# Two graph attention layers on one core: node order by blocks of eight, unpacking in halves, and 3.75 converts per chunk

## The edit

Node `b*1024 + p*8 + k` now lies on partition p in tile 8b + k, where it was node `t*128 + p`. A partition's eight nodes of a group are then neighbours in memory, and x, x1 and out move in pieces of 2 KB where pieces were 256 B. One adjacency step takes every eighth row of a block of 1024, and the pack picks every eighth column of the step as its 128 weights. The pace goes from 31/8 to 15/4 steps a chunk. From unit 16 of layer 0 on, a unit is unpacked in two halves of two chunks each, 4 half-size instructions at every chunk; each half needs one stored octet.

```diff
+    HALVES_FROM = 16
     def packed_before(n):
-        return min(ALL, FIRST + n * 31 // 8)
+        return min(ALL, FIRST + n * 15 // 4)
...
-        adj_t = adj.rearrange("(r p) (l w) -> r p l w", p=P, w=LW)
+        adj_t = adj.rearrange("(b p k) (l w) -> b k p l w", p=P, k=BIG, w=LW)
...
+        def by_block(rows):
+            return rows.rearrange("(b p k) f -> p b k f", p=P, k=BIG)
...
             def move(L, g):
-                src = src_of[L].rearrange("(t p) f -> p t f", p=P)
-                dst = dst_of[L].rearrange("(t p) f -> p t f", p=P)
+                src, dst = by_block(src_of[L]), by_block(dst_of[L])
...
             def load_adj(steps):
-                    row = s // (BIG * STEPS) * BIG + s % BIG
-                    pool.dma_start(stream[:, s % RING, :], adj_t[row, :, s // BIG % STEPS, :]).then_inc(stage_in[s % RING], 16)
+                    pool.dma_start(stream[:, s % RING, :], adj_t[s // (BIG * STEPS), s % BIG, :, s // BIG % STEPS, :]).then_inc(stage_in[s % RING], 16)
...
-            def unpack(L, g, u, b0, b1):
+            def unpack(L, g, u, b0, b1, h=None):
+                tiles = slice(0, ut) if h is None else slice(h * ut // 2, (h + 1) * ut // 2)
...
-                    ins.then_inc(unpacked, 1)
+                    ins.then_inc(unpacked, 2 if h is None else 1)
...
-                if c % CPU == 0:
-                    dve.wait_ge(unpacked, g * (CHUNKS[L] // CPU) + ((LAYER[L] + c) // CPU + 1))
+                if c % CPU in (0, CPU // 2):
+                    dve.wait_ge(unpacked, g * (CHUNKS[L] // 2) + ((LAYER[L] + c) // 2 + 1))
...
+            def words_of(octet):
+                dve.wait_ge(stored, octet + 3)
+            def unpack_halves(n):
+                h = 0 if n % CPU >= CPU // 2 else 1
+                u = n // CPU + 1 - h
+                if HALVES_FROM <= u < ALL // (2 * STEPS):
+                    b0 = n % 2 * 4
+                    if b0 == 0:
+                        words_of(2 * u + h)
+                    unpack(0, u // (CHUNKS[0] // CPU), u % (CHUNKS[0] // CPU), b0, b0 + 4, h)
...
                 for j in range(LT):
                     ins = nc.tensor.matmul(psum[:, 6 + k % 2, (j * BIG + r) * WPT:(j * BIG + r + 1) * WPT],
-                                           stream[:, step % RING, j * P:(j + 1) * P], pack_w[:, :],
+                                           stream[:, step % RING, :].rearrange("q (p k) -> q k p", k=LT)[:, j, :], pack_w[:, :],
```

More of the change, by code:

```diff
@@ L388, in load_x @@
             def load_x(L, q0, q1):
-                src = src_of[L].rearrange("(t p) f -> p t f", p=P)
+                src = by_block(src_of[L])
+                span = QT // BIG
                 for q in range(q0, q1):
-                    sp.dma_start(xall[L][:, q * QT:(q + 1) * QT, :], src[:, q * QT:(q + 1) * QT, :]).then_inc(x_in[q], 16)
+                    sp.dma_start(xall[L][:, q * QT:(q + 1) * QT, :].rearrange("p (b k) f -> p b k f", b=span),
+                                 src[:, q * span:(q + 1) * span]).then_inc(x_in[q], 16)
             def store_s(L):
@@ L400, in move @@
                 gg = g + L * LGROUPS[0]
-                gt = GTS[L]
-                src = src_of[L].rearrange("(t p) f -> p t f", p=P)
-                dst = dst_of[L].rearrange("(t p) f -> p t f", p=P)
+                src, dst = by_block(src_of[L]), by_block(dst_of[L])
                 if not (isinstance(g, int) and gg == 0):
@@ L406, in move @@
                 settled(sp)
-                sp.dma_start(x_tiles[L][:, :, :], src[:, bass.ds(g * gt, gt), :]).then_inc(xt_in, 16)
+                sp.dma_start(x_tiles[L][:, :, :].unsqueeze(1), src[:, bass.ds(g, 1)]).then_inc(xt_in, 16)
                 sp.wait_ge(y_ready, gg + 1)
                 settled(sp)
-                sp.dma_start(dst[:, bass.ds(g * gt, gt), :], y_tiles[L][:, :, :]).then_inc(y_stored, 16)
+                sp.dma_start(dst[:, bass.ds(g, 1)], y_tiles[L][:, :, :].unsqueeze(1)).then_inc(y_stored, 16)
                 sp.wait_ge(y_stored, (gg + 1) * 16)
@@ L426, in general, with row_tile @@
                 sp.wait_ge(gen_d_stored[L], 16)
[L427 to L431, removed]
-                        settled(sp)
[L433 to L442, removed]
+                with sp.Fori(0, TILES // BIG) as b:
+                    with sp.Fori(0, BIG) as k:
+                        r = b * BIG + k
+                        def row_tile(rows):
+                            return rows.rearrange("(b p k) f -> b k p f", p=P, k=BIG)[bass.ds(b, 1), bass.ds(k, 1)].rearrange(
+                                "b k p f -> (b k p) f")
+                        sp.dma_start(x_gen, row_tile(src_of[L])).then_inc(gen_x_in[L], 16)
+                        for c in range(LC):
+                            sp.wait_ge(gen_masked[L], r * LC + (c + 1))
+                            settled(sp)
+                            sp.dma_start(adj_chunk, adj_t[bass.ds(b, 1), bass.ds(k, 1), :, c, :].rearrange("b k p w -> (b k p) w")
+                                         ).then_inc(gen_in[L], 16)
+                            sp.dma_start(d_row, d_dram[L:L + 1, c * LW:(c + 1) * LW].to_broadcast((P, LW))
+                                         ).then_inc(gen_in[L], 16)
+                        sp.wait_ge(gen_y[L], r + 1)
+                        settled(sp)
+                        sp.dma_start(row_tile(y_general[L]), y_gen).then_inc(gen_y_stored[L], 16)
+                        sp.wait_ge(gen_y_stored[L], (r + 1) * 16)
+                        settled(sp)
@@ L478, in _ @@
             sp.wait_ge(finish_step, (LGROUPS[0] + LAST) * FINISH)
-            sp.dma_start(x_tiles[1][:, :, :], src_of[1].rearrange("(t p) f -> p t f", p=P)[:, LAST * GTS[1]:TILES, :]
-                         ).then_inc(xt_in, 16)
+            sp.dma_start(x_tiles[1][:, :, :], by_block(src_of[1])[:, LAST]).then_inc(xt_in, 16)
             for h in range(2):
-                t0 = LAST * GTS[1] + h * TAIL
                 sp.wait_ge(tail_y, h + 1)
-                sp.dma_start(dst_of[1].rearrange("(t p) f -> p t f", p=P)[:, t0:t0 + TAIL, :],
+                sp.dma_start(by_block(dst_of[1])[:, LAST, h * TAIL:(h + 1) * TAIL],
                              y_tiles[1][:, h * TAIL:(h + 1) * TAIL, :]).then_inc(y_stored, 16)
@@ L897, in general @@
                             link(nc.vector.tensor_scalar(score, adj_chunk, 0, None, ALU.is_gt), c * 5)
-                            link(nc.vector.tensor_tensor(masked_d, score, d_row, ALU.mult), c * 5)
+                            link(nc.vector.tensor_tensor(masked_d.rearrange("q (p k) -> q p k", k=LT),
+                                                         score.rearrange("q (p k) -> q p k", k=LT),
+                                                         d_row.rearrange("q (k p) -> q p k", k=LT), ALU.mult), c * 5)
                             link(nc.vector.tensor_scalar(score, score, FAR, -FAR, ALU.mult, ALU.add), c * 5)
@@ L950, in unpack @@
                 gt, ut = GTS[L], UTS[L]
+                tiles = slice(0, ut) if h is None else slice(h * ut // 2, (h + 1) * ut // 2)
                 half = CPU * BLOCK
-                w = words[:, u * ut:(u + 1) * ut, bass.ds(g * (gt * WPT), gt * WPT)].rearrange(
+                w = words[:, u * ut + tiles.start:u * ut + tiles.stop, bass.ds(g * (gt * WPT), gt * WPT)].rearrange(
                     "p t (k m) -> p t k m", k=gt)
                 b_out = work[:, (u % UNPACKED) * half:(u % UNPACKED + 1) * half].bitcast(U16).rearrange(
-                    "p (t k b m) -> p t k b m", t=ut, k=gt, b=8)
+                    "p (t k b m) -> p t k b m", t=ut, k=gt, b=8)[:, tiles]
                 for b in range(b0, b1):
@@ L1101, in finish_between @@
                         finish(L, g, 7)
-            def words_of(u):
-                dve.wait_ge(stored, 2 * (u + 1) + 2)
+            def words_of(octet):
[8 more added lines that the diff above has]
+                    unpack(0, u // (CHUNKS[0] // CPU), u % (CHUNKS[0] // CPU), b0, b0 + 4, h)
             def group(L, g, first, last=False):
@@ L1109, in group @@
                     if L == 0:
-                        words_of(0)
+                        words_of(1)
                     unpack(L, 0, 0, 0, 8)
@@ L1129, in group @@
                     over = c + CPU >= CHUNKS[L]
-                    if b0 < b1 and not (over and last):
+                    halves = False
+                    if L == 0:
+                        unpack_halves(chunk(0, g, c))
+                        halves = chunk(0, g, c) // CPU + 1 >= HALVES_FROM
+                    if b0 < b1 and not (over and last) and not halves:
                         if L == 0 and b0 == 0:
-                            words_of(chunk(0, g, c) // CPU + 1)
+                            words_of(2 * (chunk(0, g, c) // CPU) + 3)
                         if over:
@@ L1293, in general @@
                             ins = nc.tensor.transpose(psum[:, k // 4, (k % 4) * P:(k % 4 + 1) * P],
```

(2 more changed lines are left out.)

## The computation

```python
for W, a in ((W0, a0), (W1.T, a1)):
    h = maximum(layernorm(x), 0)
    Wh = h @ W
    e = leaky_relu((Wh @ a[:64])[:, None] + (Wh @ a[64:])[None, :], 0.2)
    att = softmax(where(adj > 0, e, -9e15), axis=1)
    x = x + elu(att @ Wh)
```

## The kernel as it stood

| | |
|---|---|
| median of three runs | 1325.66 us |
| the profiled execution, its own time | 1324.15 us |
| its span in the trace | 1322.4 us |
| PE / PEld busy | 1142.1 us (86%) / 1107.7 us (84%) |
| DVE busy | 1202.2 us (91%) |
| ACT busy | 1116.2 us (84%) |
| POOL busy | 318.6 us (24%) |
| DMA packets under 512 B | 58912 of 126831 |
| chain that ended last | PE 36%, DVE 23%, DMA 21%, issue 7%, ACT 4% |
| of it, transfers of the adjacency into the ring | 20% |

### Its profile

One profiled execution on the slowest core, in us unless ns is written; L12 is line 12 of the kernel. 1 busy time (PEld: TensorE's weight loads), 2 busy tenths in 40 slices (PEclk: granted clock), 3 DMA queues, 4 the chain that ended last, 5 costly groups with the idle time before them and its releaser, 6 DMA issues.

```text
span 1322.4 us, 47568 instructions
## 1 busy us (share of the span) xinstructions
PE 1142.1 (86%) x20810; PEld 1107.7 (84%) x20810; DVE 1202.2 (91%) x2079; ACT 1116.2 (84%) x1347; POOL 318.6 (24%) x520
## 2 busy tenths in 40 slices
PE   2739999989988999898999752999899999999997
PEld 2529988889888998888989642999899989999997
DVE  6699989989899898998999869989999999999997
ACT  2287998988988898798898746999999999999995
POOL 4345445544445454444430000000000000000000
PEclk9759999999999999999999985999999999999999
DMA  9999999999999999999993020000101010000001
GB/s 170 213 221 209 210 216 210 208 216 210 215 209 209 214 209 215 204 209 215 198 203 76 17 59 0 2 27 2 35 2 34 2 35 10 26 15 22 18 3 25
DMA packets 126831, 158.46 MB, mean 120 GB/s; under 512 B 58912, under 2 KB 59040, under 8 KB 126624
## 3 DMA queue, kind: packets, MB, share of 16 engines
q0 software_dynamic: 73728, 134.25, 54.6%
q1 hardware_dynamic: 52896, 21.11, 6.9%
HBM read 285.25 MB, written 4.26 MB: 219 GB/s over the span
## 4 chain that ended last, share of the span: by engine, by line
PE 36%; DVE 23%; DMA 21%; issue 7%; ACT 4%; POOL 1%; DVEq 0%; ACTq 0%; SPq 0%
PE psum L1334 33%; DMA stream<-in_adj_dram 20%; DVE toggle L989 5%; DVE work L994 5%; DVE work L958 4%; DVE stream L728 2%; ACT stream L593 2%; PE psum L1226 2%; DVE toggle L971 2%; ACT toggle L576 2%; PE psum L1314 1%; POOL stream L670 1%; PE psum L1248 0%; ACT sums L593 0%; DVE work L826 0%
## 5 line engine op out<-in xcount | busy, mean ns | idle before, releaser
L576 ACT ACTIVATE toggle<-s_row,steep_d 128x1024 uint8<-128x1024 f32 x907 | 962.9, 1160 | 83.8 <-PE psum L1334 83.0
L1334 PE MATMUL psum<-parts_d,toggle 128*128 128x130 f16 x8192 | 974.6, 222 | 55.2 <-DVE work L994 54.6
L1334 PE MATMUL psum<-parts_g,work 128*128 128x130 f16 x8192 | 973.7, 221 | 0.0
L1334 PEld LDWEIGHTS psum<-parts_d,toggle 128*128 128x128 fp8e4 x8192 | 800.2, 98 | 63.2 <-DVE work L994 57.0
L1334 PEld LDWEIGHTS psum<-parts_g,work 128*128 128x128 fp8e4 x8192 | 807.9, 99 | 6.7 <-issue 1.9
L670 POOL DMA_DIRECT2D stream<-in_adj_dram x512 | 317.3, 638 | 352.7 <-PE psum L1226 335.6
L989 DVE TENSOR_TENSOR toggle<-work,toggle 128x1024 int32<-128x1024 int32 x256 | 311.5, 1217 | 17.6 <-ACT toggle L576 14.7
L994 DVE TENSOR_TENSOR work<-work,toggle 128x1024 int32<-128x1024 int32 x256 | 311.1, 1215 | 0.8
L728 DVE TENSOR_SCALAR stream<-stream 128x1024 bf16<-128x1024 bf16 x512 | 209.6, 423 | 57.7 <-DMA stream<-in_adj_dram 56.3
L958 DVE TENSOR_SCALAR work<-words 128x1024 uint16<-128x1024 uint16 (+1 forms) x512 | 188.4, 420 | 0.9 <-PE psum L1334 0.8
L1226 PE MATMUL psum<-pack_w,stream 128*128 128x8 bf16 x4096 | 128.7, 167 | 43.5 <-DVE stream L728 41.1
(11 more groups left out here) (134 smaller groups left out, 319.9 us busy)
## 6 DMA issues: line engine op xcount, KB each, us to landing
stream<-in_adj_dram POOLq DMA_DIRECT2D x512, 256.0 KB, 16.2
s_row<-s_scratch SPq DMA_DIRECT2D x16, 512.0 KB, 5.8
toggle<-in_x_dram SPq DMA_DIRECT2D x4, 512.0 KB, 6.8
x_tile<-in_x_dram SPq DMA_DIRECT2D x8, 256.0 KB, 17.6
x_scratch<-y_tile SPq DMA_DIRECT2D x8, 256.0 KB, 15.6
stream<-x_scratch SPq DMA_DIRECT2D x4, 512.0 KB, 5.6
stream<-x_scratch SPq DMA_DIRECT2D x8, 256.0 KB, 4.4
out_dram<-stream SPq DMA_DIRECT2D x7, 256.0 KB, 2.6
```

The source lines that it names most:

```text
L576: ins = nc.scalar.activation(tog[L][:, c % TOG, j, :], row, ACT.Relu, scale=STEEP, bias=steep_d[:, t:t + 1])
L1334: ins = nc.tensor.matmul(psum[:, bank, COLS[third]:COLS[third + 1]], mask.bitcast(FP8), parts[e][:, t, :, :].rearrange("p k h -> p (k h)") ...
```

## Timing with the edit

Run time went up by 5.1%.

The changed kernel takes 1392.36 us (median of four runs, 1390.84 to 1394.43) beside 1325.06 us of the kernel before in the same session: a ratio of 1.051, 95% interval 1.0491 to 1.0529, so 67 us slower. The forecast was 1312 us.

A forecast was written before the change was run, and what follows sets the result against it. The prediction took layer 0 to be bound by the adjacency transfers, VectorE close behind. From 1326 us it took 19 for fewer chunks, added 8 for half instructions and took 3 for larger pieces: 1312 us, range 1296 to 1338.

The forecast's parts named there:

- half instructions: Middle of layer 0: four replace two unpacks of 426 ns, 0.2 us more per chunk, costing about 8 us of the gain.
- larger pieces: For x, x1 and out: relieve the transfer stream and the hand-over between layers by perhaps 3 us.
- Layer 0 is bound by the transfers: Layer 0: adjacency transfers set the time, DMA share 1.12 from 132 us until after 700 us, VectorE close behind.
- The rival named as the strongest: Packing in layer 0: stride-eight weight loads add about 0.8 us a chunk, about 1335 us; any slower outcome had 0.27.
- 3.9 chunks no longer follow, 4.8 us each: End of layer 0's stream: 19 us gain at most, if a chunk shrinks by 0.17 us, within 0.45 us of waiting.

## Review

### Why the prediction was wrong

**The main cause.** The changed pack takes every eighth column of a step as its 128 weights, 16 bytes apart, and a pack then takes 59 ns of TensorE where it took 24.4 (32 packs in 1.89 us instead of 0.78). With that one operand put back in the changed kernel the time was 1313.75 us instead of 1392.36; with that operand alone changed in the kernel before it was 1371.28 us. The 456 steps that are packed between chunks hold 8 packs each: 3648 x 34.6 ns = 126 us more for TensorE. The middle of layer 0 in the kernel before (first busy column):

```profile
200.00:400.00 200.00, 181.13 (x3684) 177.88 (x3682) 184.50 (x334) 174.33 (x203) 95.37 (x150) 0.97 1.12 211
400.00:600.00 200.00, 181.15 (x3661) 177.44 (x3658) 182.22 (x328) 177.03 (x217) 94.17 (x149) 0.97 1.12 210
```

TensorE was idle there for 37.7 of 400 us (9.4%), which is 57 us of the 609 us in which these steps were packed. The 69 us that do not fit into that are what the stretch from the first to the last of these packs grew by: 609.0 us before (98.5 to 707.5), 678.6 us after (102.7 to 781.3).

**The step that failed.** The forecast's sum took layer 0 to be bound by the transfers and added up fewer chunks behind the stream, half instructions and larger pieces: 1326 - 19 + 8 - 3 = 1312 us. It gave the strided weight load no term at all; the load stood beside it as a rival only. In its place the runs show 78.6 us for that load (1392.36 against 1313.75 us).

**"Layer 0 is bound by the transfers" held for the kernel before only.** With 59 ns a pack, a chunk with its packs needs 3.65 + 30 x 0.059 = 5.4 us of TensorE, more than the 5.03 us in which the transfers would have brought 3.75 steps. TensorE was busy for 645.4 of the 648 us from 132 to 780 us, and VectorE's wait for adjacency fell from 17.4 to 3.5 of 200 us.

**The rival named as the strongest was the right one, and both its chance and its price were too low.** The prediction gave the strided load about 0.8 us a chunk and "some 20 us" over the forecast, 1335 us, and 0.27 to any slower outcome. The measured 34.6 ns x 30 make 1.04 us a chunk. Its product was wrong as well: it set 5.3 us a chunk against the 5.03 us of the transfers, and over 121.6 chunks that is 33 us, not 20. Measured were 678.6 us for these chunks, 5.58 us each; with neighbouring weights in the same kernel they took 599.0 us (96.9 to 695.9), 4.93 us each. The difference, 80 us, is as large as the whole loss against that run, 78.6 us. No row of the trace before showed a strided load, but the rows showed how little idle time TensorE had for it (73.47 of 80 us busy in the stretch from 420 us), and that there are 30 such loads a chunk; with so little room an operand that no row prices should have had a wider range and a larger chance.

**"3.9 chunks no longer follow, 4.8 us each" failed.** With the new pace and the halves alone, in the old order and with neighbouring weights, the kernel took 1321.74 us, a ratio of 0.9988 (0.9972 to 1.0004), instead of the 11 us less that 19 of gain and 8 of cost make. The stream did end at the same time with more chunks done (last pack at 707.3 us, before 707.5). But what follows the last pack is not set by the number of chunks alone. The load of x1 (the output of layer 0) for layer 1 waits for the last pack, because it lands in the ring, and VectorE has the first sums of layer 1 in its order from chunk 9 of the last group on, with the masks of the remaining chunks behind them. At 15/4 the last pack falls into that very chunk (121.6 = 7 x 16 + 9.6), and VectorE stood waiting for x1 for 11.3 us, where it was 2.3 us before. From the last pack to layer 1's long matmuls it was 116.1 us before, with some ten chunks left, and 112.8 us then, with some six; in the changed kernel it was 111.1 us, and 112.5 with the strided load alone. So 3.9 chunks fewer gained about 3 us where 19 were forecast. VectorE's wait for x1 grew by 9 of the 16 us that are missing; the rest was not taken apart.

**Under TensorE's limit the pace turns into a loss.** The last pack then comes after 3.9 more chunks of matmuls, 3.65 us each, which are 14 us, with about the same time behind it. The changed kernel waited 18.0 us for x1; with the old pace of 31/8 put back it waited 1.7 us and took 1378.6 us, 14 us less. Its last pack started 21.5 us earlier, so the 14 us of matmuls are not all of that shift. The strided load alone took 1371.28 us; the 7 us between these two stay open.

**The half instructions were sized about right.** Four of them took 283 ns each, 1.13 us, where two whole ones took 0.85: 0.28 us more a chunk by their durations, with 0.2 forecast. The 8 us that the forecast took off for them did not follow from its own numbers, in which 0.17 + 0.2 us a chunk fitted into 0.45 us of waiting. Nor did they show: with the new pace and the halves alone the stream ended when it did before (707.3 and 707.5 us). They do not hold the kernel either: without the strided load VectorE was 77.00 of 80 us busy and the kernel was still faster than before.

**The larger pieces were under-sized.** Forecast were 3 us, from no row. Between two runs that differ in the order of nodes alone, both with the new pace and neighbouring weights, lie 8.0 us (1321.74 and 1313.75): the last pack comes at 695.9 instead of 707.3 us. The moves of x and x1 leave more of the DMA engines to the adjacency: their queue took 3.1% of the engines' time instead of 5.4%, and the 2.3 points are 14 us of the 609. The new row order of the adjacency is not the cause, since a MB of it took 0.93% of the engines' time in both runs.

### What to carry to other kernels

A new layout is paid where it is undone: price the access pattern of every operand that has to undo it, above all one that is loaded thousands of times on an engine with under 10% of idle time, and measure it alone where no row prices it. Before counting a gain of "less work behind the last X", look for what waits for the last X: here 111 to 116 us followed it whether six or ten chunks were left.

### What the runs showed of the hardware

Weight loads of 128 bf16 columns followed by 8-column matmuls ran at 24.4 ns a pair with neighbouring columns and with every second one, at 32.5 ns with every fourth and at 59 ns with every eighth (0.78, 0.78, 1.04 and 1.89 us for 32). That a stride of 4 bytes is free here and one of 16 makes a pair 2.4 times as long was not expected.

The Trainium skill, page "SBUF — State Buffer", section "Door 1: The DMA port swizzle", speaks of lines of 16 bytes: "each access that crosses to a new line pays a penalty". The runs agree in the direction, 59 ns where every weight lies in a line of its own. The same section of the Trainium skill counts a stride of 8 bf16 as free and asks for two accesses to a line. Here a stride of 8 bf16 made a pair 2.4 times as long, and two weights to a line, every fourth column, already cost a third; the measurement decides. What in the weight path makes the steps was not tried.

Adjacency rows 256 KB apart instead of 32 KB were read no slower: 215 against 211 GB/s in the same stretch, in the changed kernel with neighbouring weights and in the kernel before.
